# Halved first input chunks with products on ones ahead of them, and the first exponents ahead of the g work

### What does this kernel compute?

```python
# layer 0: non-local block without softmax, on x of shape (4, 256, 64, 64), n = 4096
theta_x = einsum('ic,bcn->bni', theta_w, xf) + theta_b
phi_x = einsum('ic,bcn->bin', phi_w, xf) + phi_b
g_x = einsum('ic,bcn->bni', g_w, xf) + g_b
f = theta_x @ phi_x / n
wy = w_w @ (f @ g_x) + w_b
x = batch_norm(wy, over batch and pixels) * gamma + beta + x
# layer 1: attention with pooled keys and values
theta = conv1x1(x)                      # (n, 32)
phi, g = maxpool2(conv1x1(x)), maxpool2(conv1x1(x))
attention = softmax(theta @ phi)        # 4096 x 1024
out = gamma * conv1x1(g @ attention) + x
```

### Which lines change?

The first three chunks, not just the first, are loaded, cast, subtracted and multiplied in halves. The six loads of constants that came after chunks 2 to 7 now come after chunks 6 to 11. PE gets two products of 448 columns on a tile of ones ahead of its first chunk. In the g projections ACT takes the exponent of the step before ahead of the step's other work; in the last projection DVE forms the first shift ahead of everything else, PE turns it before the last block of energies in the loop, and ACT writes it ahead of the turned g.

```diff
-EARLY_CONSTS_FROM, LATE_CONSTS_FROM = 2, 16
+EARLY_CONSTS_FROM, LATE_CONSTS_FROM = 6, 16
+HALVED = 3
+WARM = 2
+WARM_COLUMNS = 448
...
         def chunk_in(n):
 
-            return 16 * (n // XRING + (n % XRING > 0))
+            return 16 * (n // XRING + (n % XRING >= HALVED))
+
+        def split_through(n):
+
+            return n + 1 + min(n + 1, HALVED)
...
# SyncE
-                if n == 0:
+                if n < HALVED:
 
                     for h in range(2):
-                        sp.dma_start(xt_in[:, 0, half(h)], xT_v[0, 0][:, half(h)]).then_inc(xin_first[h], 16)
+                        sp.dma_start(xt_in[:, n, half(h)], xT_v[0, n][:, half(h)]).then_inc(xin_first[n][h], 16)
...
# GpSimd
             nc.gpsimd.memset(xT_t[:, :, :, C:C + 2].bitcast(F32), 1.0).then_inc(ones_set, 1)
+            nc.gpsimd.memset(e_s[:], 1.0).then_inc(warm_set, 1)
...
# ScalarE
-                if n == 0:
+                if n < HALVED:
                     for h in range(2):
-                        act.wait_ge(xin_first[h], 16)
-                        nc.scalar.copy(xT_hi(0)[:, half(h)], xt_in[:, 0, half(h)]).then_inc(tr_hi, 1)
+                        act.wait_ge(xin_first[n][h], 16)
+                        nc.scalar.copy(xT_hi(n)[:, half(h)], xt_in[:, n, half(h)]).then_inc(tr_hi, 1)
...
             for i, (kind, p) in enumerate(PROJECTIONS):
+                for e in blocks_at(i - 1):
+                    exponent1(e)
                 if kind == "tp" and p < NT:
                     theta_hi(p)
...
                 if g_at(i - 2) is not None:
                     turned_g_hi(g_at(i - 2))
-                for e in blocks_at(i - 1):
-                    exponent1(e)
+            shift_row(0)
             turned_g_hi(NC - 2)
-            shift_row(0)
             turned_g_hi(NC - 1)
...
# TensorE
                 for t in range(TL):
-                    if n == 0 and t % (TL // 2) == 0:
-                        pe.wait_ge(tr_lo, t // (TL // 2) + 1)
+                    if n < HALVED and t % (TL // 2) == 0:
+                        pe.wait_ge(tr_lo, 2 * n + t // (TL // 2) + 1)
...
+                    if b == 0:
+                        pe.wait_ge(consts, 16 * len(early_consts))
...
+            pe.wait_ge(warm_set, 1)
+            for _ in range(WARM):
+                nc.tensor.matmul(psum[:, 0, 0:WARM_COLUMNS], e_s[:, 0, 0:P], e_s[:].rearrange("p k n -> p (k n)")[:, 0:WARM_COLUMNS],
+                                 start=True, stop=True)
...
                 if g_at(i - 2) is not None:
                     turn_g(g_at(i - 2))
+                if (kind, p) == PROJECTIONS[-1]:
+                    turn_shift(0)
                 for e in blocks_at(i):
                     energies1(e)
             turn_g(NC - 2)
-            turn_shift(0)
             turn_g(NC - 1)
...
# VectorE
-                if n == 0:
+                if n < HALVED:
                     for h in range(2):
-                        dve.wait_ge(tr_hi, h + 1)
-                        tt(xT_lo(0)[:, half(h)], xt_in[:, 0, half(h)], xT_hi(0)[:, half(h)], ALU.subtract).then_inc(tr_lo, 1)
+                        dve.wait_ge(tr_hi, 2 * n + h + 1)
+                        tt(xT_lo(n)[:, half(h)], xt_in[:, n, half(h)], xT_hi(n)[:, half(h)], ALU.subtract).then_inc(tr_lo, 1)
...
             for i, (kind, p) in enumerate(PROJECTIONS):
+                if (kind, p) == PROJECTIONS[-1]:
+                    make_shift(0)
                 if g_at(i - 3) is not None:
                     split_g(g_at(i - 3))
...
-                if (kind, p) == PROJECTIONS[-1]:
-                    make_shift(0)
                 for e in blocks_at(i):
                     row_max(e)
```

More of the change, by code:

```diff
@@ L173, in nonlocal_then_attention @@
         xin = [sem(f"xin{i}") for i in range(XRING)]
-        xin_first = [sem(f"xin_first{h}") for h in range(2)]
+        xin_first = [[sem(f"xin_first{n}_{h}") for h in range(2)] for n in range(HALVED)]
+        warm_set = sem("warm_set")
         consts, consts_late = sem("consts"), sem("consts_late")
@@ L302, in _ @@
                 if n >= XRING:
-                    sp.wait_ge(tr_lo, n - XRING + 2)
-                if n == 0:
+                    sp.wait_ge(tr_lo, split_through(n - XRING))
+                if n < HALVED:
                     for h in range(2):
-                        sp.dma_start(xt_in[:, 0, half(h)], xT_v[0, 0][:, half(h)]).then_inc(xin_first[h], 16)
+                        sp.dma_start(xt_in[:, n, half(h)], xT_v[0, n][:, half(h)]).then_inc(xin_first[n][h], 16)
                 else:
@@ L363, in _ @@
             pool.wait_ge(gram_mm, NP)
-            pool.wait_ge(tr_lo, NP + 1)
+            pool.wait_ge(tr_lo, split_through(NP - 1))
             pool.wait_ge(z_cols, B)
@@ L612, in gram @@
                 b, c = divmod(n, NC)
-                if n > 0:
-                    pe.wait_ge(tr_lo, n + 2)
-                else:
+                if n >= HALVED:
+                    pe.wait_ge(tr_lo, split_through(n))
+                elif n == 0:
                     pe.wait_ge(ones_set, 1)
@@ L1045, in _ @@
                 b, c = divmod(n, NC)
-                if n == 0:
+                if n < HALVED:
                     for h in range(2):
-                        dve.wait_ge(tr_hi, h + 1)
-                        tt(xT_lo(0)[:, half(h)], xt_in[:, 0, half(h)], xT_hi(0)[:, half(h)], ALU.subtract).then_inc(tr_lo, 1)
+                        dve.wait_ge(tr_hi, 2 * n + h + 1)
+                        tt(xT_lo(n)[:, half(h)], xt_in[:, n, half(h)], xT_hi(n)[:, half(h)], ALU.subtract).then_inc(tr_lo, 1)
                     continue
-                dve.wait_ge(tr_hi, n + 2)
+                dve.wait_ge(tr_hi, split_through(n))
                 tt(xT_lo(n), xt_in[:, n % XRING], xT_hi(n), ALU.subtract).then_inc(tr_lo, 1)
```

### What did one profiled run look like?

One profiled execution on the slowest core, in us unless ns is written; L12 is line 12 of the kernel. 1 busy time (PEld: TensorE's weight loads), 2 busy tenths in 40 slices (PEclk: granted clock), 3 DMA queues, 4 the chain that ended last, 5 costly groups with the idle time before them and its releaser, 6 DMA issues.

```text
span 191.9 us, 2970 instructions; the slowest of 8 cores (189.8 to 191.9 us)
## 1 busy us (share of the span) xinstructions
PE 175.4 (91%) x1108; PEld 152.4 (79%) x1108; DVE 133.0 (69%) x222; ACT 108.5 (57%) x196; POOL 29.3 (15%) x58
## 2 busy tenths in 40 slices
PE   0769999999999989999999999987798999899992
PEld 0769999999999989998977657665366777688991
DVE  1166567557867698598527797988797899565553
ACT  5144654256566664592353676567977976845210
POOL 1000100000000000000020156000262443443400
PEclk9999999999999999999999999999759999999999
DMA  6899999999999993000000143000000001512323
GB/s 144 242 320 323 333 336 324 324 286 321 312 294 349 307 299 134 0 3 0 0 0 3 27 111 135 0 0 5 2 2 0 0 0 58 163 56 64 122 90 111
DMA packets 11230, 26.87 MB, mean 140 GB/s; under 512 B 1232, under 2 KB 2896, under 8 KB 11216
## 3 DMA queue, kind: packets, MB, share of 16 engines
q1 hardware_dynamic: 11216, 26.68, 44.2%
HBM read 24.32 MB, written 2.10 MB: 138 GB/s over the span
## 4 chain that ended last, share of the span: by engine, by line
PE 74%; ACT 8%; DVE 8%; DMA 5%; issue 3%; SPq 0%; DVEq 0%; ACTq 0%
PE psum L626 10%; PE psum L606 9%; PE psum L607 9%; PE psum L608 9%; PE psum L627 7%; PE psum L628 7%; PE psum L629 4%; DMA in_ring<-in_xT 4%; PE psum L833 4%; ACT psum L527 3%; PE psum L865 3%; PE psum L657 2%; PE psum L662 2%; DVE xT L1052 2%; ACT expT L546 1%
## 5 line engine op out<-in xcount | busy, mean ns | idle before, releaser
L626 PE MATMUL psum<-xT 128*128 128x258 f32 x128 | 45.5, 355 | 8.1 <-DVE xT L1049 5.0
L1052 DVE TENSOR_TENSOR xT<-in_ring,xT 128x1024 fp32r<-128x1024 f32 x31 | 37.5, 1223 | 17.4 <-ACT xT L447 17.3
L447 ACT CAST xT<-in_ring 128x1024 fp32r<-128x1024 f32 x31 | 32.2, 1052 | 11.4 <-DMA in_ring<-in_xT 11.4
L627 PE MATMUL psum<-xT 128*128 128x258 f32 x128 | 37.8, 295 | 0.0
L628 PE MATMUL psum<-xT 128*128 128x258 f32 x128 | 37.7, 295 | 0.0
L626 PEld LDWEIGHTS psum<-xT 128*128 128x128 f32 x128 | 25.9, 202 | 8.7 <-issue 5.0
L629 PE MATMUL psum<-xT 128*128 128x130 f32 x128 | 29.7, 232 | 0.0
L387 POOL TENSOR_SCALAR pT<-expT 128x1024 fp32r<-128x1024 f32 x16 | 20.1, 1256 | 43.4 <-ACT expT L546 43.4
L627 PEld LDWEIGHTS psum<-xT 128*128 128x128 f32 x128 | 26.1, 204 | 0.1
L629 PEld LDWEIGHTS psum<-xT 128*128 128x128 f32 x128 | 25.8, 201 | 0.0
L628 PEld LDWEIGHTS psum<-xT 128*128 128x128 f32 x128 | 25.8, 201 | 0.0
(11 more groups left out here) (187 smaller groups left out, 319.5 us busy)
## 6 DMA issues: line engine op xcount, KB each, us to landing
in_ring<-in_xT SPq DMA_DIRECT2D x31, 512.0 KB, 10.2
xl<-in_x SPq DMA_DIRECT2D x8, 512.0 KB, 10.5
xadd<-in_x SPq DMA_DIRECT2D x4, 512.0 KB, 4.2
out_y<-ostage SPq DMA_DIRECT2D x6, 256.0 KB, 2.4
in_ring<-in_xT SPq DMA_DIRECT2D x2, 256.0 KB, 2.8
out_y<-ostage SPq DMA_DIRECT2D x4, 128.0 KB, 1.9
wgtT<-in_wgtT SPq DMA_DIRECT2D x1, 256.0 KB, 9.8
theta<-theta SPq DMA_DIRECT2D x4, 64.0 KB, 2.0
```

The costliest lines, as they stand in the source:

```text
L447: nc.scalar.copy(xT_hi(n), xt_in[:, n % XRING]).then_inc(tr_hi, 1)
L626: nc.tensor.matmul(gram_bank(b, GRAM_C)[:, 0:SYMW], own[:, 0:P], own[:, 0:SYMW], start=first, stop=last)
L627: nc.tensor.matmul(gram_bank(b, GRAM_A)[:, 0:SYMW], low[:, 0:P], own[:, 0:SYMW], start=first, stop=False)
L1052: tt(xT_lo(n), xt_in[:, n % XRING], xT_hi(n), ALU.subtract).then_inc(tr_lo, 1)
```

### How fast was the old version?

| | before |
|---|---|
| time, median of 3 runs | 193.07 us (193.03 to 193.61) |
| the profiled execution's own time | 193.71 us |
| its span on the slowest core | 191.9 us |
| PE busy | 175.4 us, 91% of the span |
| DVE, ACT, POOL busy | 133.0, 108.5, 29.3 us |
| ACT's cast of a whole chunk | 1052 ns each; idle before it 11.4 us in all, ended by the DMA |
| DVE's subtraction of a whole chunk | 1223 ns each |
| PE waits in the stage of the Gram products | 5.0 us for the first half chunk, 3.1 us for three later chunks |
| PE waits for the first exponents | 2.4 us in five waits |

### Did it help?

Run time went down by 1.3%.

The changed kernel took 191.04 us (median of 4 runs, 190.13 to 192.03) against 193.34 us of the kernel before: a ratio of 0.9869 with a 95% interval of 0.984 to 0.9898, so 2.5 us or 1.3% faster. (The two medians lie 2.30 us apart; the gains in this text go by the ratios.) The forecast was 188.9 us, a gain of 4.2 us.

A forecast was written before the change was run, and what follows sets the result against it. The prediction took PE to bound the front, with chunk 3's arrival deciding, and exponent waits to cost time in the g projections: 193.07 - 3.6 + 0.4 - 1.0 = 188.9 us, range 186.9 to 191.0.

The forecast's parts named there:

- 1.0 us for the orders: g projections: exponent first ends PE's waits; 6 steps, 2.2 us against 2.3 us now, and the earlier shift give 1.0 us.
- 3.2 us for the front: Front: 3.6 us won at chunk 3's start, less 0.4 us for later places limited by loads of x.
- DVE's list: g projections: with the exponent first, DVE's work of 2.2 us a step becomes the limit, against steps of 2.3 us.
- an earlier shift: g projections: counted as a gain, together with 6 shorter steps making 1.0 us; no size of its own.
- five waits of 2.4 us: g projections: PE's waits for ACT's exponent, one of them 0.43 us, 2.4 us in five; they go with the exponent first.
- the start of 17.77 us: Front: when PE begins chunk 3 in the kernel before, the point from which the gain was counted.
- the 3.6 us: Front: chunk 3 ready near 14.1 us instead of starting at 17.77 us, 3.6 us won.
- 0.4 us off for later loads of x: After the early front: 0.4 us taken off the gain for later places where loads of x become the limit.
- chunk 3's arrival: Front: chunks 0 to 2 are done by about 14 us either way, so chunk 3, landing near 11.8 us, decides.
- the constants' 1.0 us: Front: about 0.3 MB of constants leaves the queue ahead of chunk 3; at 315 GB/s this is 1.0 us.
- the double pace by 8 us: Front: PE's double pace comes by 8 us if the products on ones count for it, by 11 us at the latest.
- The way to the other side: PE keeps half pace beyond 17 us, exponents delay bias and turned g 0.3 us a step: near 194.0 us; slower 0.06.

### Why was the prediction right or wrong?

The change made the kernel 2.5 us faster (ratio 0.9869), where 4.2 us were forecast, and the cause is twofold. With the new orders in the g projections alone the ratio was 0.9928, 1.4 us; with the new front alone it was 0.9923, 1.5 us. In the orders what pays is the exponent ahead of the g work: moved alone, it shortens the stretch from the first block of energies to the first product of attention by 1.84 us on all eight cores. In the front PE starts chunk 3 about 1.9 us earlier in the mean of the cores, of which 1.4 us are left where the front ends, at the first product of the first image's small stage. The forecast had the direction, and 1.0 us for the orders, but 3.2 us for the front; the ratio puts its 193.07 us at 190.5 us, near the upper end of its range of 186.9 to 191.0 us.

**The g projections: right in mechanism for the exponent, with one wrong sign, and near in the sum by luck.** The forecast said that ACT's exponent stood behind a bias that waited for DVE, that with the exponent first PE's waits for it would go, that DVE's list would be the next limit, and that an earlier shift would help. The first part holds: the first five blocks of energies began every 1.95 us instead of 1.95 and 2.65 us in turn, and the stretch from the first block to the first product of attention fell from 14.56 to 13.38 us on all eight cores. Of the five waits of 2.4 us that the forecast counted, though, only two, 0.95 us, lie between these blocks; behind them three waits for exponents, 1.5 us on the slowest core, are still there after the change. The forecast set DVE's list at 2.2 us a step; the three rows of DVE in a step do add up to 2.19 us, but they overlap, and the step was 1.95 us. PE is busy throughout these steps, and DVE in all but the first, so the rows do not tell which of the two is the limit. What the forecast counted as a further help, the earlier shift, was a loss. With the exponents moved alone the stretch took 12.72 us; with the shift moved as well, 13.38 us: PE, in order, reached the shift ahead of the last block in the loop and waited 0.67 us for DVE's split of g, and again 0.92 us before the first product of attention. So 1.0 us came near the measured 1.2 to 1.4 us because two errors met: the exponent was worth 1.84 us and not six steps of 0.1 us, and the shift cost 0.65 us.

**The front: the step that failed is the start of 17.77 us from which the 3.6 us were counted.** The forecast read when chunk 3 started on the slowest core of the kernel before (17.77 us), worked out when it could start (14.1 us), and took the difference as won. The second number was right: 14.17 us was measured on the slowest core after, and 14.05 us in the mean of the eight. The first was that of one core: in the same execution of the kernel before chunk 3 started at 13.91 to 17.77 us, at 15.43 us in the mean, and on four of the eight cores by 14.64 us, since there PE was at the double pace from chunk 1 on, while on the slowest core it was at half pace until 17.24 us. Three executions with the front of before have means of 15.43, 16.27 and 15.92 us for the start of chunk 3 and 29.56, 29.78 and 29.56 us for the end of the front; three with halves and later constants have 14.05, 13.67 and 14.08 us and 28.30, 27.98 and 28.32 us. That is 1.9 us won at chunk 3 and 1.4 us at the end; the latest core of each execution ended its front at 30.5 to 31.0 us before and 28.9 to 29.4 us after. On the core from which the forecast was read the front did end 3.5 us earlier, 27.48 instead of 30.99 us, but that is chance: with the front unchanged the same core ended it at 29.59 and 28.38 us in the two other executions. A row of the slowest core shows the worst draw of something that varies, and the slowest core of the next execution is another.

**What stops the front now.** The forecast took 0.4 us off for later loads of x. In the mean of the cores this was about right: of 1.9 us won at chunk 3, 0.5 us were lost again. On the latest core of each execution it was more: 2.9 us won at chunk 3 (17.5 to 14.6 us in the mean of three executions), 1.7 us left at the end. PE, ahead of its old schedule, waited 0.79 us on the slowest core for chunk 9, which landed at 24.14 us after 14.11 us on its way, or, on other cores and with the front changed alone, up to 1.0 us for the last constant, which the change itself had put behind chunk 11. The waits are shown; that the front would end earlier without them is not, since no run took them away.

**Which part of the front counts.** The forecast gave chunk 3's arrival, through the constants, as what decides, whichever way PE got through chunks 0 to 2. In the kernel before that is not so: with the constants moved back alone ACT could cast chunk 3 0.5 us earlier, but PE started it no earlier in the mean (15.41 against 15.43 us), since chunk 1 still came whole, on the slowest core after a gap of 2.09 us, and was worked at half pace there. The ratio was 0.9991. With the halves PE starts chunk 1 1.3 us earlier, and then the arrival of chunk 3 does decide: with the constants put back into their old places its start moved by 0.8 us and the end of the front with it, and the changed kernel fell back to a ratio of 0.9954, with the mean core span of the kernel that has the new g orders alone (189.4 and 189.3 us). So only both together give a gain that is clear in the time. The fronts of the profiled executions, one of each kernel, are less sharp: they ended 0.9 us earlier with the constants alone and 0.5 us earlier with the halves and no later constants, so it is not shown that each alone is worth nothing.

The reason given for the constants' 1.0 us does not fit the kernel. Only one load of 6 KB was issued between chunks 2 and 3, not 0.3 MB; the other five were issued behind chunk 3. Moving them still brought ACT's cast of chunk 3 forward, by 0.5 us without the halves and 0.8 us with them (12.22 to 11.46 us). A load of a whole chunk landed 10.2 us after its issue (median of the kernel before), so later loads were under way at the same time; that they held chunk 3 up in this way is likely, but not shown.

**The products on ones.** The forecast left open whether they bring the double pace by 8 us or it comes by 11 us, and held the sum to be the same. The sum was the same: without them the ratio was 0.987 against 0.9869. The dates were too narrow: PE was at the double pace for good from some time between 5.2 and 14.3 us with them, and between 9.6 and 13.6 us without, depending on the core.

**The way to the other side**, small pieces that keep the half pace beyond 17 us and exponents that delay g by 0.3 us a step, did not come: no core of the changed kernel was slow past 14.3 us in its front, and the steps became shorter.

### What carries over to other kernels?

Before a gain is read from the slowest core, see the same stretch on the other cores: what varies from core to core is won only down to where the others already are. Two obstacles in a row, here a chunk that comes whole and constants among the loads that follow, can each give no time that shows when removed alone and 1.5 us when removed together. In an engine that works in order, moving an urgent item forward pays when what it waits for is done by then (the exponent, 1.8 us) and costs when it is not (the shift, 0.65 us).

### What did the runs show of the hardware?

TensorE's pace at the start is not a fixed delay. In one execution of the changed kernel, with the same products on ones ended on each core, cores 3, 4 and 5 worked their first chunk at the double pace from 5.2 to 5.9 us on, while core 2 had slow products, 258 columns in 0.21 us against 0.12 us, in its first chunk, fast ones from 7.5 us on, and after a wait of 1.73 us slow ones again from 11.1 to 13.7 us. Core 5 kept the double pace across a wait of 2.38 us. The two spacings are those of the levels of 1.2 and 2.4 GHz. The granted clock of the records read 1.00 from 4 to 10 us on all four cores alike, though core 2 was slow for part of that time, so there the pace has to be read from the starts of the products; from 11 to 13 us core 2's records read 0.50. The Trainium skill says the same of the first point (TensorE: Matmul & The Clock Gate, The HAM clock gate): the number of slow products at the start differs from run to run of one kernel, and one should not fit to a count. This trace agrees, from core to core of one execution: of the second products of the tiles up to 17 us, 0 to 7 were slow on the eight cores.

In the first attention steps the granted clock fell by half on every core of the profiled executions before and after, and it stayed there for different times. On core 7 of the kernel after, PE had been busy for 1.83 and 1.96 of 3.00 us in the two stretches up to the fall, with no gap above 0.92 us. Its windows: stretch, length, busy time of PE, PEld, DVE, ACT, POOL with their instructions, granted clock, DMA share, GB/s:

```profile
130.00:133.00 3.00, 1.83 (x6) 0.78 (x5) 2.66 (x6) 2.71 (x8) 0.00 (x0) 1.00 0.00 0
133.00:136.00 3.00, 1.96 (x6) 0.86 (x5) 2.83 (x3) 3.00 (x7) 1.89 (x2) 0.91 0.01 3
136.00:139.00 3.00, 2.77 (x7) 2.19 (x8) 2.93 (x7) 2.45 (x7) 1.91 (x2) 0.50 0.00 0
139.00:142.00 3.00, 2.67 (x9) 1.54 (x8) 1.55 (x2) 1.08 (x2) 0.19 (x1) 0.50 0.00 0
142.00:145.00 3.00, 3.00 (x8) 2.32 (x8) 1.73 (x2) 1.79 (x4) 1.04 (x1) 0.50 0.00 0
145.00:148.00 3.00, 3.00 (x13) 2.35 (x13) 1.85 (x2) 1.86 (x3) 0.69 (x1) 0.88 0.00 0
```

Cores 5 and 7 took 21.7 and 21.6 us for these steps, the other six 19.2 to 19.8 us, so core 7 ended last although its front was not late. In the profiled execution of the changed kernel with the constants put back, one core with a granted clock of 1.00 throughout took 17.7 us. Over all runs the mean granted clock was nearly the same before and after (0.980 and 0.978), and the mean of these steps over the cores is 19.6 to 20.1 us in all the kernels here, so no gain or loss of the change is seen in it; it can decide which core is the slowest, as here, and no run tried to remove it.
